# Flamingo block on one core: six up projections of the first FFN group issued inside the last batch's attention

### What does this kernel compute?

```python
def attention(x, latents, Wq, Wkv, Wout, gm, bm, gl, bl):
    xn, ln = layernorm(x, gm, bm), layernorm(latents, gl, bl)
    q = ln @ Wq
    k, v = split(concat([xn, ln], axis=-2) @ Wkv, 2)      # 974 keys
    q, k, v = heads(q), heads(k), heads(v)
    sim = einsum('bhid,bhjd->bhij', q / scale, k)         # scale = 64 ** -0.5
    attn = softmax(sim - max(sim))
    return merge(einsum('bhij,bhjd->bhid', attn, v)) @ Wout

def ffn(x, W_fc, W_proj):
    y = square(relu(x @ W_fc.T)) @ W_proj.T
    mem = 0
    for _ in range(5):
        mem = 0.9 * mem + y - (mem > 1)
        spk += mem > 1
    return spk / 5

x = x + tanh(g_xattn) * attention(ctx, norm(x), ...)
x = x + tanh(g_ffn) * ffn(norm(x), W_fc, W_proj)
```

### What does the change do?

Six up products of the first FFN group (four more than before) are issued within the last batch, `up` can be issued pass by pass, their relus, squares and low parts are taken there too, and the first four down products surround the output projection: one ahead of it, three behind. The pieces of weights are ordered and split to suit, and more of them are loaded earlier. In memory `hT`, `relu` and `h32` lie ahead of `wp`, over buffers of the attention that are dead by then, and the last output projection goes to the banks `heads_out` and `maxes`, because `score` now holds the down products. `down`, `relus`, `squares` and `h_lo_part` are only moved up in the file, with the same text.

```diff
-        top = sb(a, "top", [P, 2, 2 * L])
         vrow = sb(a, "vrow", [P, D])
         sb(a, "spare2", [P, 4 * L - D])
+        top = sb(a, "top", [P, 2, 2 * L])
         vals = sb(a, "vals", [P, TILES, D])
...
-        wp = sb(bb, "wp", [P, 2, FC, D], F32R)
         relu = sb(bb, "relu", [P, 2, TG])
         h32 = sb(bb, "h32", [P, 2, TG])
+        hT = sb(bb, "hT", [P, 3, 2, TG], F32R)
+        wp = sb(bb, "wp", [P, 2, FC, D], F32R)
         fin = sb(bb, "fin", [P, 4, D])
-        hT = sb(bb, "hT", [P, 3, 2, TG], F32R)
         spikes = sb(bb, "spikes", [P, DC * TG], BF16)
...
+        UPS = 6
+        LAG = 2
         SLOTS = 8
-        PIECES = [("up", j) for j in range(EARLY)]
-        for j in range(FC):
-            PIECES.append(("down", j))
-            if j + EARLY < FC:
-                PIECES.append(("up", j + EARLY))
-
-
-        WITH = [range(EARLY + 2 * j, min(EARLY + 2 * j + 2, len(PIECES))) for j in range(FC)]
-        assert sum(map(len, WITH)) + EARLY == len(PIECES)
+        PIECES = [("up", j) for j in range(UPS)] + [("down", j) for j in range(UPS - LAG)]
+        for j in range(UPS, FC):
+            PIECES += [("up", j), ("down", j - LAG)]
+        PIECES += [("down", j) for j in range(FC - LAG, FC)]
+        AHEAD = 2 * UPS + 2
+
+
+        def with_neurons(j):
+            at = AHEAD + 2 * (j - UPS)
+            return range(at, min(at + 2, len(PIECES)))
 
...
         def out_bank(b, i):
 
-            return score[:, i, :] if isinstance(b, int) else work[i]
+            return (heads_out, maxes)[i][:, :] if isinstance(b, int) else work[i][:, :]
 
...
             for n in range(SLOTS - 1):
                 load_piece(n)
 
-            sp.wait_ge(s_mm, NA * PAIRS * STEPS_S)
-            load_piece(SLOTS - 1)
-
-            for n in range(SLOTS, SLOTS + EARLY):
+            sp.wait_ge(s_mm, (NA * PAIRS - 1) * STEPS_S)
+            for n in range(SLOTS - 1, SLOTS + 10):
                 load_piece(n)
 
             residual(NA - 1, True)
             load_fin(0)
-            for n in range(SLOTS + EARLY, len(PIECES)):
...
-            def up(g, j):
+            def up(g, j, lo=0, hi=len(PASSES)):
                 n = TOK[g]
-                if g == 0 and j < 2:
+                if lo > 0:
+                    pass
+                elif g == 0 and j < 2:
                     pe.wait_ge(kq_done, NA * 12 - 1 + j)
                 elif j < 2:
                     pe.wait_ge(relu_done, g * FC)
                 else:
                     pe.wait_ge(relu_done, g * FC + (j - 1))
                 pe.wait_ge(fw_lo, PIECES.index(("up", j)) + 1)
-                product(up_bank(j)[:, 0:n], lambda i, k: wf[:, i, j, k * P:(k + 1) * P],
-                        lambda i, k: zT[:, i, k, 0:n], DC).then_inc(up_mm, 1)
+                for m in range(lo, hi):
+                    w, a_ = PASSES[m]
+                    for k in range(DC):
+                        mm = pe.matmul(up_bank(j)[:, 0:n], wf[:, w, j, k * P:(k + 1) * P], zT[:, a_, k, 0:n],
+                                       start=(m == 0 and k == 0), stop=(m == len(PASSES) - 1 and k == DC - 1))
+                if hi == len(PASSES):
+                    mm.then_inc(up_mm, 1)
...
@@ -670,17 +692,26 @@
                 max_rows(b, 2)
                 totals(b, 1)
                 scores(b, 3, 0, last=True)
+                up(0, 0)
                 scores(b, 3, 1)
-                up(0, 0)
+                up(0, 1)
+                up(0, 2, 0, 1)
                 max_transposes(b, 3)
+                up(0, 2, 1, 2)
                 max_rows(b, 3)
-                up(0, 1)
+                up(0, 2, 2, 3)
+                up(0, 3)
+                up(0, 4)
                 attend(b, 2)
                 totals(b, 2)
                 attend(b, 3, maxes)
                 totals(b, 3, maxes)
+                up(0, 5)
                 pe.wait_ge(top_done, NA * PAIRS * FOLDS)
+                down(0, 0)
                 out_projection(b, True)
+                for j in range(1, UPS - LAG):
+                    down(0, j)
...
             def first_group():
-                pe.wait_ge(z_lo, 4)
-                for j in range(FC):
-                    if j == 2:
-
-                        for i in range(2):
-                            pe.wait_ge(x1_done[i], NA + 1)
-                    if j > 1:
-                        up(0, j)
-                        down(0, j - 2)
+                for j in range(UPS, FC):
+                    up(0, j)
+                    down(0, j - LAG)
+                for i in range(2):
+                    pe.wait_ge(x1_done[i], NA + 1)
                 group_transposes(1)
-                down(0, FC - 2)
-                down(0, FC - 1)
+                for j in range(FC - LAG, FC):
+                    down(0, j)
 
...
             def last_batch(b):
+                copy_values(b, 3)
                 exponentials(b, 1)
-                copy_values(b, 3, 4, 5)
+                copy_values(b, 4, 5)
                 kq_hi_parts(b, 2, 2)
                 group_variances(0)
                 exponentials(b, 2)
@@ -1028,18 +1063,35 @@
                 group_hi(0, 0, 1, 2, 3)
                 split_weights(0)
                 copy_scores(b, 3, 0, 1)
+                split_weights(1, 2)
+                relus(0, 0)
+                copy_scores(b, 3, 2, 3)
+                split_weights(3)
                 exponentials(b, 4)
-                split_weights(1)
-                copy_scores(b, 3, 2, 3)
                 exponentials(b, 5)
+                split_weights(4)
+                relus(0, 1)
+                squares(0, 0)
+                relus(0, 2)
                 exponentials(b, 6)
                 exponentials(b, 7)
+                squares(0, 1)
+                relus(0, 3)
                 heads_hi(b, 1)
-                split_weights(2, 3)
+                split_weights(5)
+                squares(0, 2)
+                relus(0, 4)
+                act.wait_ge(pv_done, NA * PAIRS)
+                split_weights(6)
                 heads_hi(b, 2)
-                split_weights(4, 5)
                 heads_hi(b, 3)
-                split_weights(6, 7)
+                split_weights(7, 8, 9)
+                squares(0, 3)
+                relus(0, 5)
+                split_weights(10, 11)
+                squares(0, 4)
+                split_weights(12, 13)
+                squares(0, 5)
 
...
             def group(g):
-                for j in range(FC):
-                    if g > 0 or j > 1:
-                        relus(g, j)
-                    elif j == 0:
-                        relus(g, 0, 1)
-                        act.wait_ge(wo_mm, NA * 2)
+                for j in range(UPS if g == 0 else 0, FC):
+                    relus(g, j)
                     if g == 0:
-                        split_weights(*WITH[j][:1])
+                        split_weights(*with_neurons(j)[:1])
                     squares(g, j)
                     if g == 0:
-                        split_weights(*WITH[j][1:])
+                        split_weights(*with_neurons(j)[1:])
                     if j == MOMENTS[g] + 1:
                         group_variances(g + 1)
                     if j == MOMENTS[g] + 3:
...
+            def h_lo_part(g, j):
+                n = TOK[g]
+                dve.wait_ge(h_done, g * FC + (j + 1))
+                dve.wait_ge(h_hi, g * FC + (j + 1))
+                dve.tensor_tensor(h_part(g, j, 1), h32[:, j % 2, 0:n], h_part(g, j, 0).bitcast(F32),
+                                  ALU.subtract).then_inc(h_lo, 1)
 
...
@@ -1409,28 +1441,38 @@
                 heads_lo(b, 0)
                 query_maxima(b, 2)
                 group_lo(0, 0, 1, 2, 3)
+                split_weights(0)
                 subtract(b, 4)
-                split_weights(0)
+                subtract(b, 5)
                 folds(b, 3, 1)
-                subtract(b, 5)
+                split_weights(1, 2)
                 folds(b, 3, 2, 3)
                 maxima(b, 3)
-                split_weights(1)
+                split_weights(3)
                 query_maxima(b, 3)
                 subtract(b, 6)
+                split_weights(4)
                 subtract(b, 7)
                 normalise(b, 1)
+                h_lo_part(0, 0)
+                last_sums(b)
+                h_lo_part(0, 1)
+                split_weights(5)
                 heads_lo(b, 1)
-                last_sums(b)
-                split_weights(2)
                 normalise(b, 2)
+                split_weights(6)
                 heads_lo(b, 2)
-                split_weights(3)
                 normalise(b, 3, maxes)
                 heads_lo(b, 3)
-                split_weights(4, 5, 6, 7)
-                for i in range(2):
-                    gated_residual(b, i)
+                h_lo_part(0, 2)
+                split_weights(7, 8, 9)
+                h_lo_part(0, 3)
+                gated_residual(b, 0)
+                split_weights(10, 11)
```

(63 more changed lines are left out.)

### What does the profiler show before the change?

How to read it: one execution, slowest core, us unless ns; L and a number is a source line. 1 busy time by engine, 2 the same in 40 slices (tenths; PEclk the granted TensorE clock), 3 DMA queues, 4 the chain that set the end, 5 groups by cost and what they waited for, 6 DMA issues and landing times.

```text
span 1098.0 us, 19326 instructions
## 1 busy us (share of the span) xinstructions
PE 1060.3 (97%) x7105; PEld 869.7 (79%) x7105; DVE 745.1 (68%) x1164; ACT 589.9 (54%) x1125; POOL 294.8 (27%) x270
## 2 busy tenths in 40 slices
PE   4999999999999999999999999997999999999996
PEld 3888878877887877887887787775788888998885
DVE  5567877877867787686787786768432555585765
ACT  5547646555744754764655584464544433445535
POOL 3024435324444353333532444323000000000000
PEclk9999999999999999999999999998999999999998
DMA  7301000201201101010020200122530000201011
GB/s 200 117 1 45 31 24 12 71 0 33 73 0 33 69 4 33 24 48 8 25 73 0 72 0 0 34 70 72 164 96 1 20 1 20 97 1 39 20 58 39
DMA packets 31511, 47.43 MB, mean 43 GB/s; under 512 B 2416, under 2 KB 10624, under 8 KB 31472
## 3 DMA queue, kind: packets, MB, share of 16 engines
q1 hardware_dynamic: 31132, 46.39, 13.1%
q10 hardware_dynamic: 340, 0.52, 0.2%
HBM read 39.56 MB, written 7.34 MB: 43 GB/s over the span
## 4 chain that ended last, share of the span: by engine, by line
PE 94%; DVE 3%; DMA 1%; issue 1%; SPq 0%; ACT 0%; DVEq 0%; ACTq 0%
PE work L438 53%; PE score L769 13%; PE heads_out L558 9%; PE score L521 8%; PE score L453 2%; PE maxes L543 1%; PE heads_out L570 1%; PE maxes L533 1%; PE score L783 1%; PE heads_out L438 1%; DMA xin<-in_x 1%; PE score L438 1%; DVE on L1333 0%; DVE probs L1286 0%; DVE top L1263 0%
## 5 line engine op out<-in xcount | busy, mean ns | idle before, releaser
L1723 POOL TENSOR_TENSOR dsum<-dsum,probs 125x448 f32<-125x448 f32 x186 | 225.1, 1210 | 14.6
L438 PE MATMUL work<-wv,xT 128*125 128x512 f32 (+1 forms) x768 | 187.2, 397 | 0.0
L438 PE MATMUL work<-xT,wk 128*128 128x488 f32 (+1 forms) x768 | 185.5, 392 | 0.6 <-DVE xT L1361 0.6
L438 PEld LDWEIGHTS work<-wv,xT 128*125 128x125 f32 (+1 forms) x768 | 137.7, 183 | 36.6 <-issue 2.3
L438 PEld LDWEIGHTS work<-xT,wk 128*128 128x128 f32 x768 | 140.3, 188 | 31.5 <-issue 4.6
L438 PE MATMUL work<-zT,wf 128*128 128x512 f32 (+1 forms) x768 | 164.0, 364 | 1.0 <-issue 1.0
L908 ACT ACTIVATE probs<-score 125x448 f32<-125x448 f32 (+1 forms) x256 | 119.9, 550 | 70.1 <-PE score L521 69.6
L438 PEld LDWEIGHTS work<-zT,wf 128*128 128x128 f32 x768 | 131.6, 189 | 23.8 <-issue 1.4
L1720 POOL TENSOR_TENSOR dsum<-probs 125x448 f32<-125x448 f32 x31 | 36.5, 1178 | 423.5 <-ACT probs L914 423.5
L1286 DVE TENSOR_TENSOR probs<-probs,maxes 125x1792 f32<-125x1792 f32 x64 | 128.2, 2013 | 6.4 <-PE maxes L543 5.9
L769 PE MATMUL score<-hT,wp 128*128 128x512 f32 (+1 forms) x576 | 117.7, 354 | 0.0
(11 more groups left out here) (178 smaller groups left out, 1422.4 us busy)
## 6 DMA issues: line engine op xcount, KB each, us to landing
xin<-in_ctx SPq DMA_DIRECT2D x42, 250.0 KB
neuron<-in_L_ffn_W_fc SPq DMA_DIRECT2D x16, 256.0 KB, 4.3
neuron<-in_L_ffn_W_proj SPq DMA_DIRECT2D x16, 256.0 KB, 2.8
xres<-in_x SPq DMA_DIRECT2D x16, 224.0 KB, 2.6
x_scratch<-xres SPq DMA_DIRECT2D x16, 224.0 KB, 2.3
out<-fin SPq DMA_DIRECT2D x14, 256.0 KB, 2.0
xin<-in_x SPq DMA_DIRECT2D x14, 224.0 KB, 9.4
zt<-x_scratch SPq DMA_DIRECT2D x3, 1024.0 KB, 6.0
```

The costliest lines, as they stand in the source:

```text
L438: mm = pe.matmul(bank, lhs(i, k), rhs(j, k), start=(n == 0), stop=(n == len(passes) * chunks - 1))
L1723: pool.tensor_tensor(total[0:ROWS[t]], total[0:ROWS[t]], tile(t), ALU.add).then_inc(dchain if t < TILES - 1 else dsum_done, 1)
```

### How long did it take before?

| | |
|---|---|
| time, median of 3 | 1096.56 us (1096.43 to 1097.73) |
| time of the profiled execution | 1099.81 us |
| its span in the profile | 1098.0 us |
| TensorE matmul (PE) busy | 1060.3 us, 97% of the span |
| TensorE weight load (PEld) busy | 869.7 us, 79% |
| VectorE (DVE) busy | 745.1 us, 68% |
| ScalarE (ACT) busy | 589.9 us, 54% |
| GpSimd (POOL) busy | 294.8 us, 27% |
| mean granted TensorE clock | 0.992 of full |

### What was expected?

TensorE was taken to bound the kernel nearly everywhere, but to stand idle between the last scores and the FFN loop. At most 13.8 us less 3 of kept idle gave some 11 us: 1085.5 us, between 1082 and 1091.

### Did it help?

New time over old: 0.9865, so faster.

The changed kernel takes 1082.11 us (1082.05 to 1082.53), against 1097.14 us (1096.43 to 1098.18) of the kernel before over the same runs: ratio 0.9865, 95% interval 0.9853 to 0.9876, so 15.0 us faster. The profiled execution took 1082.14 us, with a span of 1080.3 us.

A forecast was written before the change was run, and what follows sets the result against it.

The forecast's parts named there:

- the softmax chain through VectorE: Last heads' softmax before the output projection: added weight splits, subtractions and an up push it some 4 us, to about 768 us.
- the idle that stays: About 3 us of TensorE idle kept in the forecast, as filler runs out near 766 us and ups may await banks.
- the projection's excess: Last output projection's 24 matmuls take 8.35 us against 5.44 at the usual pace: 2.9 us claimed to come back if covered.
- the ceiling of 13.8: Most the change could return between last scores and FFN loop: idle of 9.9 and 1.0 us plus projection's 2.9 us.

### Why was the prediction right, and where it was short?

The prediction was that the change makes the kernel faster by about 11 us, to 1085.5 us, within 1082 to 1091; it took 1082.11 us, 15.0 us less than before, 0.1 us inside the fast edge of that range. Direction and mechanism were right and the size was short by about a quarter of the gain; that the time still fell inside the range owes something to luck, as two terms of the gain were left out.

**The main cause** is that the up products and one down now stand where TensorE had waited for the softmax of the last heads. In the traces TensorE's idle time there falls from 10.87 to 1.13 us (9.74 us gained), and the attention product and the output projection behind the two long gaps take 4.4 us less. With two of the added ups moved back behind the projection, their relus and one pair of weight splits with them, the time rose by 7.1 us to 1089.2 us; with the first down alone moved back it rose by 3.9 us to 1086.0 us. In the stretch itself that was 6.0 and 2.8 us, of which 5.4 and 2.7 us are the lengths of the moved products: at these two places each product moved ahead of the projection was worth its own length. Added as if they did not depend on each other, the two runs undo 8.8 of the 14.1 us; the other 5.3 us, with the ups among the scores and those behind the maxima, were read from the traces and not undone by a run.

The same 14 us come out at the projection. Five products more stand ahead of it (13.6 us less behind it), it is 2.7 us faster itself, the wait of 1.0 us behind it is gone, and it starts 3.3 us later after the last scores: 14.0 us.

**What bounds the stretch.** The attention behind the first long gap starts 0.17 us after ScalarE's last exponential has ended, in the kernel before (751.34 and 751.51 us) as in the one after (749.34 and 749.51), though the profile gives no releaser for it; these exponentials wait for VectorE's subtractions. The prediction said that the softmax chain through VectorE holds the projection, and that it would move some 4 us later. It did move: the projection's last operand was ready 28.9 us after the start of the last scores before, and 32.2 us after it now, 3.4 us later. Timeline of VectorE in the kernel after, the end of that chain (reciprocal, normalisation, low part):

```profile
760.48 1.56 DVE L1358 RECIPROCAL on<-maxes 128x224 f32<-128x224 f32 x1
762.07 0.39 DVE L1360 TENSOR_TENSOR on<-maxes,on 128x224 f32<-128x224 f32 x1
763.01 0.45 DVE L1365 SCALAR_TENSOR_TENSOR oT<-on,shift,oT 128x224 fp32r<-128x224 f32 x1 [0.55 <-ACT oT L999]
```

So a longer chain on VectorE went with a shorter kernel: while it ran, TensorE did work that it had done later. The chain and the filler end within 0.41 us of each other, which is why so little idle is left. By these rows one more operation on VectorE ahead of the last `oT` would go straight into the time; no run tried it.

**First term mis-sized: the idle that stays.** Of the 13.8 us that idle and slow projection hold at most, about 3 us were kept for a gap ahead of the projection and for an up that waits on its relu. The waits of the kernel after are these, all of TensorE's between 725 and 800 us:

```profile
PE work L606 <- DVE wf L1417: 0.5, 1, 0.5
PE heads_out L438 <- DVE oT L1365: 0.4, 1, 0.4
PE heads_out L558 <- issue: 0.2, 1, 0.2
```

That is 1.1 us in place of 3. The estimate of when the chain ends (some 4 us later) was good; the gap ahead of the projection was sized at about 2 us and measured 0.4. No wait of TensorE ends on a relu: ScalarE, 13.30 us busy in 15, kept up.

**Second term, left out: the slow attention.** The sum took the projection's excess (2.9 us, measured 2.69) and left out the attention's, though its 4.93 us stood in the rows it rested on and a product of the same size takes 3.25. That is 1.68 us. Put together: the ceiling of 13.8, less 1.1 of idle, plus 1.7, less 0.2, is 14.2 us, where the stretch gave 14.1.

**Third term, left out: the earlier copy of values.** The prediction looked only behind the last scores. Some 40 us ahead of them TensorE had waited 0.51 us for a copy on ScalarE, and the maxima behind it were held up too; with the copy ahead of the exponentials this part takes 40.7 us in place of 41.8, a gain of 1.2 us. It is 40.7 us in all three kernels with the new order and 41.8 in both with the old one. That the copy is the cause is read from the wait; no run moved the copy alone.

**What the slow matmuls are worth alone.** Idle products put into the two long gaps of the kernel before, with nothing else changed, brought the attention to 3.25 and the projection to 5.83 us, yet the time fell only from 1097.04 to 1095.32 us. The attention's share was lost again in waiting for VectorE's chain. So the slow attention counts in the sum only together with the idle time behind it, where filler takes the place of both.

**The clock.** The granted clock was 0.80 in the 15 us that held the idle, and the projection behind it took 8.35 us; with the idle covered it is 1.00. Windows of one us in the kernel before, in the attention that starts at 751.51 us behind 3.22 us of idle and right behind it, show two levels, 0.50 and 1.00 of the full clock (third number from the end):

```profile
752.50:753.50 1.00, 1.00 (x9) 0.79 (x7) 1.00 (x2) 0.47 (x1) 0.02 (x1) 0.50 0.00 0
756.50:757.50 1.00, 1.00 (x14) 0.93 (x12) 1.00 (x3) 0.00 (x0) 0.00 (x0) 1.00 0.00 0
```

The Trainium skill, page "TensorE: Matmul & The Clock Gate", section "What's actually happening", says that TensorE's clock is halved, to 1.2 GHz, when the engine has been idle and released to 2.4 GHz by activity, with no step between the two. The trace agrees: 0.50 and 1.00 in these windows. The attention ran only in part at the lower level, so it went from 3.25 to 4.93 us and not to twice its length, and it was back at 3.25 us when the gap was filled.

**What stays open.** The start of the kernel varies from one execution to the next: the first scores began at 40.4 us in the profiled execution of before, 38.1 with the idle products, and 38.0, 38.4 and 39.7 in the changed kernel and its two variants. From there to the last batch all five take 652.5 us, and from the second group's transposes to the end 248.5 us, so the other layout of memory shows in neither part. What makes the first loads arrive sooner or later was not tried.

### What carries over to other kernels?

In this kernel a gap on the bounding engine was worth its idle time plus what the products behind it lost to the lower clock; count both, over all products behind the gap, and then subtract only what the filler cannot reach. Read also where else the change reorders an engine: a stretch 40 us ahead of the gap, where one copy moved on another engine, gave 1.2 us here. As far as this case shows, filler is sized against the chain that ends the gap: lay both out from a common event, let the filler's own splits and relus lengthen the chain, and stop where both end together. Filling a gap with useless work shows cheaply which part is clock and which is waiting, and here most was waiting.

### What did the runs show of the hardware that was not expected?

- Much the same idle does not always lower the clock. 3.14 us ahead of the projection, in the kernel with the first down behind it, left the projection at full speed (3.02 and 2.94 us for its halves), while 3.59 us at the same place in the kernel before made it 8.35 us, and 3.22 and 3.92 us ahead of the attention made that 4.93 us in two kernels. In the kernel with idle products an up behind waits of 0.59 and 1.06 us took 4.61 us; behind the same waits the same up takes 3.06 us in the kernel before.
- A slow matmul need not cost its excess. That up took 1.55 us more; VectorE's subtractions behind the maxima began 0.7 us later after the scores, and 0.4 us of that came back at an operation of VectorE that took 0.45 in place of 0.81 us. The projection started 0.3 us later.
- A split of weights on VectorE that takes 0.68 us in the changed kernel (at 744.90 us) took 1.69 us in the kernel with the first down moved (at 745.27 us), with GpSimd adding probabilities in both; the attention behind it started 1.0 us later after the scores. The changed kernel lost about as much a little later, where VectorE's first addition over the probabilities took 2.02 us against 1.08; at the next operation both stand 21.6 us after the start of the last scores. The cause was not tested. The Trainium skill, page "SBUF — State Buffer", section "Who interferes with whom", says that a VectorE instruction with two SBUF inputs contends with a GpSimd instruction that reads SBUF, because the port pair that the two engines share is an exclusive lock. The split has two such inputs, and GpSimd's additions take 1.2 us each, so a wait for one of them would fit.
